# A transformer stack on one core: a deeper pipeline of tiles, with token shifts and value windows made by DMA

### What is the reference?

```python
def shift_tokens(t):                       # second half of the features, one token later
    a, s = jnp.split(t, 2, -1)
    s = jnp.pad(s, ((0, 0), (1, 0), (0, 0)))[:, :-1]
    return jnp.concatenate([a, s], -1)

def attn_layer(x, Wqkv, qs, ksc, Wo):      # 16 heads of 64
    q, k, v = heads(x @ Wqkv)
    q, k = l2norm(q) * qs, l2norm(k) * ksc
    q = q * cos * scale + rotate_half(q) * sin * scale
    k = k * cos / scale + rotate_half(k) * sin / scale
    return local_attention(q, k, v) @ Wo   # windows of 32; each sees itself and the one before

def ffn_layer(x, g, bln, W1, b1, W2, b2):
    a, gate = jnp.split(layernorm(x, g, bln) @ W1 + b1, 2, -1)
    return a * gelu(gate) @ W2 + b2

for i in range(6):
    x = attn_layer(shift_tokens(x), Wqkv[i], q_scale[i], k_scale[i], Wo[i]) + x
    x = ffn_layer(shift_tokens(x), ln_g[i], ln_b[i], W1[i], b1[i], W2[i], b2[i]) + x
```

### Which lines change?

The stack's rounds are rewritten. Tiles T to T+5 are now in flight in round T: finish of T, feed-forward of T+1, attention of T+2, k, values and norms of T+3, entry and q of T+4, and the shifted load of T+5. The token shifts are DMAs between SBUF buffers (SHIFTED_IN, and the third part of MID). The values are projected once, into V_ROWS, and ten DMAs lay them out as windows in V_WINDOWS. The joined copy of MID is gone; statistics are read from MID with a stride. The clearing of MID before every sequence is gone, since the edge is a DMA from ZEROS. Each layer is a loop over three sequences of eight unrolled rounds and a fourth sequence unrolled behind it, in which the loads of the next layer's weights are placed. Both sums of cosine and sine products, the normalising and the row maxima are still on VectorE, the powers on GpSimd. The diff, cut to its core:

```diff
-        TILE = [sb(f"TILE{i}", [P, P]) for i in range(2)]
-        MID = [sb(f"MID{i}", [P, P]) for i in range(2)]
-        TILE_T = [sb(f"TILE_T{i}", [P, WIN + P]) for i in range(2)]
+        SHIFTED_IN = [sb(f"SHIFTED_IN{i}", [P, P]) for i in range(2)]
+        MID = [sb(f"MID{i}", [P, 3, 64]) for i in range(2)]
+        TILE_T = [sb(f"TILE_T{i}", [P, P]) for i in range(2)]
+        V_ROWS = [sb(f"V_ROWS{i}", [P, 2, 512]) for i in range(2)]
...
-            def shift_mid():
-
-                wait(e, "hm_ready", T + 1)
-                wait(e, "qkT_ready", 4 * TA + 4)
-                e.matmul(PS_TR[0][:, 0:64], SHIFT[:, :], MID[s][:, 64:128], start=True, stop=False)
-                e.matmul(PS_TR[0][:, 0:64], EDGE[:, :], MID[1 - s][:, 64:128], start=False, stop=True)\
-                    .then_inc(S["shift_ps"], 1)
-
-            def values(w):
-
-
-                if w == 0:
-                    wait(e, "h_ready", T + 1)
-                if w == 1:
-                    wait(e, "xsT_ready", TF + 1)
-                    wait(e, "hm_ready", TA)
-                if w >= 2:
-                    wait(e, "v_ready", TF * NWIN + (w - 1))
-                for h in range(2):
-                    x = e.matmul(PS_MIX[w % 2][64 * h:64 * h + 64, :], TILE_T[sf][:, WIN * w:WIN * w + SPAN],
-                                 Wqkv[:, 2 * INNER + 512 * h:2 * INNER + 512 * h + 512], start=True, stop=True)
-                x.then_inc(S["v_ps"], 1)
-
...
-        def act_enter(e, TF, sf, tile):
-
-
-            wait(e, "xsT_ps", TF)
-            e.activation(TILE[sf][:, :], H[:, tile, :].rearrange("p a d -> p (a d)"), ACT.Copy)\
-                .then_inc(S["hs_ready"], 1)
-            e.activation(TILE_T[sf][:, 0:WIN], TILE_T[1 - sf][:, P:P + WIN], ACT.Copy)
-            wait(e, "xsT_ps", TF + 1)
-            e.activation(TILE_T[sf][:, WIN:], PS_MIX[1][:, 3 * P:], ACT.Copy)
-            e.drain().then_inc(S["xsT_ready"], 1)
-
...
+        IN_DMAS, MID_DMAS, V_DMAS = 16 * 3, 16 * 2, 16 * 10
+
+        def parity_count(per_tile, tile, side):
+
+            return tile * (per_tile // 2) + (per_tile - per_tile // 2 * side)
+
+        def rounds(e, first, one_round):
+
+            for T in range(first, 0):
+                one_round(T, T % TPB, None)
+            with e.Fori(0, DEPTH) as L:
+                with e.Fori(0, BATCH - 1) as b:
+                    for r in range(TPB):
+                        one_round((L * BATCH + b) * TPB + r, r, None)
+                for r in range(TPB):
+                    one_round((L * BATCH + (BATCH - 1)) * TPB + r, r, L)
+
...
+            def project(off, i):
+
+                t, s = T + off, (r + off) % 2
+                if i == 0:
+                    wait(e, "xsT_ready", t + 1)
+                    wait(e, "turned", 2 * t)
+                    if L is not None and r + off == TPB:
+                        e.wait_ge(S["q_load"], L * 16 + 32)
+                else:
+                    wait(e, "turned", 2 * t + 1)
+                    if L is not None and r + off == TPB:
+                        e.wait_ge(S["kv_load"], L * 16 + 32)
+                e.sem_inc(S["pe_step"], 1)
+                for j in range(2):
+                    col = (2 * i + j) * 512
+                    x = e.matmul(PS_QK[:, 512 * j:512 * j + 512], TILE_T[s][:, :], Wqkv[:, col:col + 512], start=True, stop=True)
+                x.then_inc(S["qk_ps"], 1)
+
+            def enter(off):
+
+                t, s = T + off, (r + off) % 2
+                if isinstance(T, int):
+                    wait(e, "v_ready", 2 * t)
+                wait(e, "gelu_ready", 3 * t - 6)
+                wait(e, "in_shifted%d" % s, parity_count(IN_DMAS, t, s))
+                e.sem_inc(S["pe_step"], 1)
+                e.transpose(PS_MIX[1][:, 3 * P:], SHIFTED_IN[s][:, :], IDENT[:, :]).then_inc(S["xsT_ps"], 1)
+
...
+            def values(off, h):
+
+                t, s = T + off, (r + off) % 2
+                if h == 0:
+                    if not isinstance(T, int):
+                        e.wait_ge(S["h_ready"], t - 1)
+                else:
+                    wait(e, "hm_ready", t - 1)
+                e.sem_inc(S["pe_step"], 1)
+                e.matmul(PS_MIX[h][:, :], TILE_T[s][:, :], Wqkv[:, 2 * INNER + 512 * h:2 * INNER + 512 * h + 512],
+                         start=True, stop=True).then_inc(S["v_ps"], 1)
+
...
+            def pv(off, hb):
+
+                t, s = T + off, (r + off) % 2
+                if hb == 0:
+                    wait(e, "v_spread%d" % s, parity_count(V_DMAS, t, s))
+                wait(e, "pt_ready", 2 * t + (hb + 1))
+                e.sem_inc(S["pe_step"], 1)
+                for p in range(4 * hb, 4 * hb + 4):
...
+            deep = lambda off: not isinstance(T, int) or T + off >= 0
+            if deep(2):
+                scores(2)
+            if deep(3):
+                project(3, 1)
+                values(3, 0)
+                values(3, 1)
+            if deep(2):
+                p_transposes(2, 0)
+                p_transposes(2, 1)
+            if deep(1):
+                xn_transpose(1)
+            if deep(2):
+                pv(2, 0)
+                pv(2, 1)
+            if deep(3):
+                qk_transposes(3, 0, 0)
+            if deep(1):
+                ff_up(1)
+            if deep(3):
+                qk_transposes(3, 0, 1)
+            enter(4)
+            if deep(2):
+                o_transposes(2)
+            project(4, 0)
+            if deep(2):
+                out_project(2)
+            if deep(3):
+                qk_transposes(3, 1, 0)
+                qk_transposes(3, 1, 1)
+                masks(3)
+            if deep(1):
+                ff_down(1)
+
+        def act_round(e, T, r, L):
+
+            def leave_first(off):
+
+                t, s = T + off, (r + off) % 2
+                wait(e, "xsT_ps", t + 3)
+                e.activation(TILE_T[s][:, :], PS_MIX[1][:, 3 * P:], ACT.Copy).then_inc(S["xsT_ready"], 1)
+
...
+            def copy_v(off, h):
+
+                t, s = T + off, (r + off) % 2
+                if h == 0 and (not isinstance(t, int) or t >= 1):
+                    wait(e, "v_spread%d" % (1 - s), parity_count(V_DMAS, t - 1, 1 - s))
+                wait(e, "v_ps", 2 * t + (h + 1))
+                e.activation(V_ROWS[s][:, h, :], PS_MIX[h][:, :], ACT.Copy).then_inc(S["v_ready"], 1)
+
...
+            deep = lambda off: not isinstance(T, int) or T + off >= 0
+            if deep(2):
+                exps(2)
+            if deep(3):
+                copy_v(3, 0)
+            if deep(2):
+                copy_p(2, 0)
+                copy_p(2, 1)
+            if deep(3):
+                square(3, 1)
+                copy_v(3, 1)
+            if deep(1):
+                gates(1)
+            if deep(3):
+                keys_before(3)
+                copy_qk(3, 0, 0)
+            leave_first(4)
+            if deep(2):
+                copy_o(2, 0)
+            if deep(3):
+                copy_qk(3, 0, 1)
+            if deep(2):
+                copy_o(2, 1)
+            square(4, 0)
+            if deep(3):
+                copy_qk(3, 1, 0)
+                copy_qk(3, 1, 1)
+
...
+            def stats(off):
+
+                t, s = T + off, (r + off) % 2
+                wait(e, "mid_shifted%d" % s, parity_count(MID_DMAS, t, s))
+                e.bn_stats(STATS[:, :], MID[s][:, 0:3:2, :])
+                e.drain()
+                e.bn_aggr(MEAN_VAR[:, :], STATS[:, :])
+                e.drain()
+                e.tensor_scalar(VAR_EPS[:, :], MEAN_VAR[:, 1:2], EPS, None, ALU.add).then_inc(S["var_ready"], 1)
+
...
+            deep = lambda off: not isinstance(T, int) or T + off >= 0
+            if deep(0):
+                finish(0)
+            if deep(2):
+                row_max(2)
+            if deep(1):
+                stats(1)
+            if deep(3):
+                normed(3, 0)
+            if deep(1):
+                xn(1)
+            if deep(2):
+                row_sum(2)
+            if deep(1):
+                xn_affine(1)
+            if deep(2):
+                sum_inverse()
+            if deep(3):
+                square_sums(3, 1)
+            if deep(2):
+                att_out(2)
+            if deep(3):
+                new_tables(3, 1)
+                turn_sin(3, 1)
+                turn_cos(3, 1).then_inc(S["turned"], 1)
+                add_turned(1)
+                normed(3, 1)
+            if deep(1):
+                hidden(1)
+            square_sums(4, 0)
+            if deep(2):
+                residual(2)
+            new_tables(4, 0)
+            turn_cos(4, 0)
+            turn_sin(4, 0).then_inc(S["turned"], 1)
+            add_turned(0)
+
...
+            deep = lambda off: not isinstance(T, int) or T + off >= 0
+            if deep(1):
+                rstd(1)
+            if deep(3):
+                norms(3, 1)
+            norms(4, 0)
+
+        def sp_round(e, T, r, L):
+
```

(241 more changed lines are left out.)

407 lines of the change are left out of this document (128 added, 279 removed).

### Where does the old version spend its time?

The page is one execution under the profiler, slowest core; times in us unless marked ns, Lnnn a source line. Parts: engine busy times, 40 slices in busy tenths (PEclk is TensorE's granted clock), DMA queues, the critical chain, the costliest instruction groups (busy, mean ns, idle before and its releaser), DMA issues.

```text
span 7300.4 us, 194331 instructions
## 1 busy us (share of the span) xinstructions
PE 5692.2 (78%) x80213; PEld 3476.8 (48%) x80406; DVE 5513.6 (76%) x9202; ACT 3741.7 (51%) x6123; POOL 1739.7 (24%) x2158
## 2 busy tenths in 40 slices
PE   7755864775487458888888888888888888888888
PEld 2243133224313335555555555555555555555555
DVE  5574766567575668888888888888888888888888
ACT  3551462256146325555555555555555555555555
POOL 0040021004001222232232222322222223222232
PEclk7886786688678779999999999999999999999999
DMA  1000000000000000000000000000000000000000
GB/s 39 7 1 15 9 3 1 18 9 1 12 13 3 1 26 2 2 2 16 2 2 2 10 7 2 2 9 9 2 2 2 16 2 2 2 16 2 2 2 13
DMA packets 37576, 52.29 MB, mean 7 GB/s; under 512 B 9685, under 2 KB 23769, under 8 KB 36058
## 3 DMA queue, kind: packets, MB, share of 16 engines
q1 hardware_dynamic: 36954, 42.73, 2.1%
HBM read 34.31 MB, written 8.39 MB: 6 GB/s over the span
## 4 chain that ended last, share of the span: by engine, by line
issue 38%; POOL 12%; DVE 10%; POOLq 3%; DVEq 1%; PE 0%; ACT 0%; ACTq 0%
POOL b_INV_NORM L1211 12%; DVE b_UNIT_QK L1127 3%; DVE b_SQUARE_SUM L1099 3%; DVE b_ROW_SUM L1161 3%; POOLq L1210 2%; DVEq L1162 1%; POOLq L1292 0%; POOLq L843 0%; DVE b_SUM_INV L1163 0%; POOL b_RSTD L1215 0%; DVE b_H L1324 0%; PE b_PS_QK L863 0%; DVEq L1101 0%; DVE b_LN_STATS L1316 0%; POOL b_LN_RSTD L1288 0%
## 5 line engine op out<-in xcount | busy, mean ns | idle before, releaser
L1211 POOL TENSOR_TENSOR b_INV_NORM<-b_SQUARE_SUM,b_NHALF 128x16 f32<-128x16 f32 x388 | 1138.2, 2933 | 57.0
L1048 ACT ACTIVATE b_V_WINDOWS<-b_PS_MIX 128x512 f32<-128x512 f32 x776 | 439.3, 591 | 1048.8 <-PE b_PS_MIX L907 1048.8
L907 PE MATMUL b_PS_MIX<-b_Wqkv,b_TILE_T 128*64 128x512 f32 x3104 | 781.7, 624 | 111.4 <-DVE b_MID L1359 90.3
L608 DVE TENSOR_REDUCE a_MAX_HALF<-a_PS_MAX 128x1 f32<-128x512 f32 x1024 | 644.2, 684 | 261.5 <-PE a_PS_MAX L279 242.7
L483 ACT ACTIVATE a_PROBS_T<-a_PS_WIDE 128x1024 f32<-128x1024 f32 x512 | 512.4, 1026 | 569.5 <-PE a_PS_WIDE L301 567.0
L863 PE MATMUL b_PS_QK<-b_Wqkv,b_TILE_T 128*128 128x512 f32 x1556 | 758.6, 610 | 2.8 <-DVE b_TURN_SIN L1106 2.4
L1215 POOL TENSOR_TENSOR b_RSTD<-b_VAR_EPS,b_NHALF 128x1 f32<-128x1 f32 x192 | 105.7, 550 | 2385.7 <-DVE b_VAR_EPS L1141 2385.7
L1127 DVE TENSOR_TENSOR b_UNIT_QK<-b_TURN_COS,b_INV_NORM 128x1024 f32<-128x1024 f32 x388 | 475.6, 1226 | 262.5 <-POOL b_INV_NORM L1211 244.4
L279 PE MATMUL a_PS_MAX<-a_K_PACK,a_Q_PACK 64*128 64x512 bf16 x1024 | 434.2, 445 | 179.7 <-DVE a_MAX_HALF L608 162.9
L1040 ACT ACTIVATE b_SQUARES<-b_PS_QK 128x1024 f32<-128x1024 f32 x389 | 398.3, 1024 | 220.1 <-PE b_PS_QK L863 220.1
L1112 DVE TENSOR_TENSOR b_TURN_COS<-b_TURN_COS,b_TURN_SIN 128x1024 f32<-128x1024 f32 x389 | 476.7, 1225 | 35.9
(11 more groups left out here) (214 smaller groups left out, 11059.8 us busy)
## 6 DMA issues: line engine op xcount, KB each, us to landing
parts_dram<-a_QK_PARTS SPq DMA_DIRECT2D x24, 256.0 KB, 2.3
a_Q_PACK<-parts_dram SPq DMA_DIRECT2D x384, 16.0 KB
a_K_PACK<-parts_dram SPq DMA_DIRECT2D x384, 16.0 KB
b_Wqkv<-wqkv_dram SPq DMA_DIRECT2D x6, 1024.0 KB, 4.9
b_Wqkv<-wqkv_dram SPq DMA_DIRECT2D x6, 512.0 KB, 3.6
b_Wo<-wo_dram SPq DMA_DIRECT2D x6, 512.0 KB, 3.9
out_dram<-X SPq DMA_DIRECT2D x1, 2048.0 KB, 8.7
b_W_UP<-w_dram SPq DMA_DIRECT2D x6, 341.0 KB
```

Source lines behind the costliest of these rows:

```text
L608: e.tensor_reduce(MAX_HALF[:, a, qt, h:h + 1], PS_MAX[h][:, :], AX.X, ALU.max).then_inc(S["mx_red"], 1)
L907: x = e.matmul(PS_MIX[w % 2][64 * h:64 * h + 64, :], TILE_T[sf][:, WIN * w:WIN * w + SPAN], Wqkv[:, 2 * INNER + 512 * h:2 * INNER + 512 * ...
L1211: e.tensor_tensor(INV_NORM[:, i, :], SQUARE_SUM[:, i, :], NHALF[:, :], ALU.pow).then_inc(S["rn_ready"], 1)
```

### How fast was the old version?

| | us |
|---|---|
| median of 3 runs | 7307.99 (7279.57 to 7327.39) |
| profiled execution, its own time | 7302.62 |
| its span | 7300.4 |
| PE (TensorE) busy | 5692.2 (78%) |
| DVE (VectorE) busy | 5513.6 (76%) |
| ACT (ScalarE) busy | 3741.7 (51%) |
| POOL (GpSimd) busy | 1739.7 (24%) |

### What happened to the run time?

Run time went down by 5.0%.

The changed kernel takes 6941.03 us (median; 6929.66 to 6955.15) against 7309.02 us (7279.57 to 7327.39): a ratio of 0.9501, 95% interval 0.9463 to 0.9539. 368 us come off, where about 500 were forecast.

The account below looks back on a forecast made before the run. VectorE was to bound the stack's rounds: 196 of 21.3 us (4175) against 194 of 24.1 (4675), 500 us off 7308, about 6800 us, range 6620 to 6990.

Parts of the forecast that it names:

- VectorE's waits would go: On VectorE, waits for the shifted MID (1.4 us a round) and GpSimd's norms (1.35) should both go.
- VectorE then sets the round: Per round of the stack, VectorE keeps about 19.6 us of work, TensorE about 18, so VectorE is the limit.
- 18 us of matmuls: TensorE's work per round was to fall from 20.9 us to about 18.
- The 1.7 us added to VectorE's work: Allowance per round for the attention chain and PS_QK, drains, tables and layer ends, giving 21.3 us.
- The single PS_QK: Project, square and sum of the next q follow the k turn and nearly fill VectorE's time there.
- Half of the value projection goes: On TensorE, the value projection falls from 4.06 us a round to 1.9.
- The rival: Fifteen small DMAs per tile or added TensorE semaphore steps hold rounds over 24.5 us; 25 give 7530 us; slower 0.08.
- The round before, 24.1 us: Stack round before the change: 41.5 rounds in 1000 us, 24.1 us each, VectorE and TensorE waiting for each other.

### Why the prediction had the direction and the range right and the size too large

**The main cause.** The rewritten rounds take a round that nothing disturbs from 22.8 to 19.8 us, which alone would be worth about 580 us. The eight unrolled rounds give most of 2.2 us of each round back: TensorE stops inside its runs of small matmuls (scores and attention product) until its next code has come. The proof is the same pipeline with 24 of 32 rounds of each layer in a loop of two (the special cases at the start of three sequences dropped): it takes 6622 us instead of 6941, loads 35 instead of 132 blocks of code in 1000 us, and TensorE's unexplained waits fall from 98.7 to 14.7 us. What is left is the 5% measured. Why the kernel before, with 101 blocks in 1000 us, waited so much less is open; its loads fall more often outside those runs (104 of 345 inside, against 249 of 466), but no run tried that alone. The loop shortens the code of all engines at once; that TensorE's code matters most is read from the waits, since VectorE's own unexplained wait at the head of its round was 10.9 us in 1000.

**VectorE's waits would go.** Right. The forecast was that the norms and the shifted MID would have other VectorE work ahead of them. The wait for GpSimd's norms fell from 56.1 to 8.1 us in 1000, the wait for the shifted MID from 59.6 to nothing, the residual's from 26.1 to 0.3.

**VectorE then sets the round, with about 19.6 us of work.** Right only where the code is loaded: there the round is 19.8 us with 19.04 us of VectorE, and with the loop of two rounds VectorE is busy 94.7%. In the kernel as changed it fails: leaving out both sums of cosine and sine products, 2.45 us of VectorE a round, saved 76 of 480 us (one run). The prediction took TensorE's load for its 18 us of matmuls. Its waits for code were in no term, though the trace of the kernel before had some too: 13.9 us of "issue" in 1000 ahead of the attention product.

**The 1.7 us added to VectorE's work for chain, drains, tables and layer ends, 21.3 us a round in all.** This is the term that was mis-sized. The mean round was 22.0 us, 3.0 above VectorE's 19.04: 0.8 in every round and 2.2 for disturbances. The sum was 194 rounds of 24.1 us before (4675) and 196 of 21.3 after (4175). The traces have, by the starts of the residual, 192 rounds of 23.93 before (4594) and 193 of 21.96 after (4238). So the 500 us shrink by 63 us for the rounds after and by 81 for the rounds before, whose 24.1 us came from a stretch with layer ends in it and were counted for two rounds too many. That leaves 356 us; the two profiled executions lie 347 us apart, the medians 368.

**The single PS_QK, one buffer for q and k in turn, nearly fills VectorE's time.** Borne out, though a second buffer was not tried. Without both sums in the two-round loop, with 2.45 us less of VectorE, only 115 us of some 350 in the 144 looped rounds came off (one run), and VectorE's largest wait was for the squares of the next projection (57.5 us in 1000).

**Half of the value projection goes.** Right in size, 168.4 us to 89.4 in 1000. What it is worth was measured by doing each projection twice: 217 us, 1.1 of 1.95 us a round. So TensorE was no bystander, and more than half of the gain hangs on this part of the change. The depth of the pipeline was not tried alone.

**The rival: fifteen small DMAs a tile or more semaphore steps.** The DMAs' traffic is cleared. Cut to one row each they left the time (6951 us) and the waits as they were, with the DMA share down from 0.24 to 0.04. The number of DMAs and the semaphore steps were not tried alone; the undisturbed rounds of 19.8 us hold all of them.

**The round before, 24.1 us.** It was taken as one average. In truth it was 22.8 us undisturbed and a first round of 28.3 us in each sequence. Taking out the clearing at the start of a sequence saved the kernel before 52 us (7248 against 7298), so a seventh of the gain may be due to that and not to the depth of the pipeline. Another 50 us of VectorE's work went with the cosine and sine tables, made once a layer instead of once a sequence (28 operations of 0.69 us instead of 100); the forecast did not count this saving. What the tables and the rest of the slow first round cost in time was not tried alone.

### What carries over to other kernels?

Deepening a pipeline by unrolling can have a price that busy shares don't show: here the "issue" time inside runs of tiny matmuls was code that had not come, 98.7 us in 1000 with a body of eight rounds and 14.7 with most rounds in a body of two. When a trace shows such waits, try a body short enough to stay loaded. The special cases would then need data (tables, masks) instead of code, which no run here tried: the two-round loop left them out. And read the round of a kernel from its undisturbed rounds and its disturbed ones apart; the average mixes two causes with two remedies.

### What did the runs show of the hardware?

A long unrolled body was slower than a short one. With eight rounds in the body code was loaded in every round, two to four blocks of it; a body of two rounds stayed loaded, 19 or 20 rounds of each layer without a block, and saved 300 us, 2.1 us for each round in it. The Trainium skill, "Runtime: NRT & Kernel Launch", section "Instruction fetch mechanics", says that code comes in blocks of 16 KiB, the next fetched while one executes, that this is mostly hidden, and that full unrolling is preferred where possible. The traces agree on the blocks (132 of them are 2.16 MB). On the hiding the measurement says otherwise for these dense runs, where the waits were up to 3.2 us each. On unrolling it says otherwise for eight rounds against two in the body of a loop; no run here unrolls the stack in full.

A wait can cost TensorE more than its length. Windows view of the changed kernel around the wait of 2.71 us: ahead of it, in it, and the stretch behind it (the third column from the end is the granted clock):

```profile
4101.00:4103.00 2.00, 2.00 (x114) 1.85 (x114) 2.00 (x3) 1.80 (x3) 1.85 (x2) 1.00 0.52 162
4103.20:4105.80 2.60, 0.00 (x0) 0.00 (x0) 1.42 (x2) 0.00 (x0) 0.92 (x1) 1.00 0.09 23
4106.00:4109.00 3.00, 3.00 (x25) 1.41 (x21) 2.57 (x3) 0.09 (x1) 0.00 (x0) 0.62 0.16 42
```

The clock is full (2.4 GHz) ahead of the wait. Behind it the granted clock is 0.62 on average, so at the lower level (1.2 GHz) for most of these 3 us. The projection of k that follows the scores took 3.28 us there. In the two-round loop, with no wait ahead of it, the same four matmuls took 1.98 us (timelines of the changed kernel and of the two-round loop: start us, us, what):

```profile
4106.21 3.28 PE L883 MATMUL b_PS_QK<-b_Wqkv,b_TILE_T 128*128 128x512 f32 x4
```

```profile
4101.58 1.98 PE L883 MATMUL b_PS_QK<-b_Wqkv,b_TILE_T 128*128 128x512 f32 x4
```

This is one wait; on average over 4000 to 5000 us a matmul of this line took 676 ns in the changed kernel and 626 in the two-round loop.
